# Attention scores from two rounded-float32 parts per operand, with two heads as row tiles of 64

**Profile.** How to read it: one execution, slowest core, us unless ns; L and a number is a source line. 1 busy time by engine, 2 the same in 40 slices (tenths; PEclk the granted TensorE clock), 3 DMA queues, 4 the chain that set the end, 5 groups by cost and what they waited for, 6 DMA issues and landing times.

```text
span 1138.4 us, 19676 instructions
## 1 busy us (share of the span) xinstructions
PE 1076.0 (95%) x5888; PEld 476.7 (42%) x5888; DVE 857.1 (75%) x1091; ACT 725.2 (64%) x1309; POOL 240.4 (21%) x185
## 2 busy tenths in 40 slices
PE   7989899989999999998998999899999999999996
PEld 6867222222222222222222222222223388878885
DVE  6569688868878887886887788688785257778776
ACT  5544677767767776776776777677777843344442
POOL 5865500000000000000000000000000265566643
PEclk9989899989999998998999999899999999999999
DMA  7572412133022121303303030330320322212111
GB/s 236 185 204 98 97 34 36 37 47 47 20 47 50 24 46 29 47 19 60 51 21 47 19 47 19 61 52 19 54 68 7 83 81 75 73 54 72 41 37 37
DMA packets 61521, 67.82 MB, mean 60 GB/s; under 512 B 11312, under 2 KB 46768, under 8 KB 61488
## 3 DMA queue, kind: packets, MB, share of 16 engines
q1 hardware_dynamic: 57248, 63.22, 24.6%
q10 hardware_dynamic: 4240, 4.19, 1.1%
HBM read 45.49 MB, written 21.50 MB: 59 GB/s over the span
## 4 chain that ended last, share of the span: by engine, by line
PE 70%; DVE 7%; issue 6%; DMA 5%; POOL 5%; ACT 4%; SPq 2%; ACTq 0%; DVEq 0%; POOLq 0%
PE ps L496 21%; PE ps L564 20%; PE ps L459 18%; DMA k_stack<-k_parts 4%; PE ps L655 4%; PE ps L531 2%; POOL f_lo L1304 2%; SPq L286 2%; DVE out_sb L1074 1%; DVE fused L1109 1%; PE ps L695 1%; ACT probs L767 1%; POOL y_n L1294 1%; ACT silu L863 1%; PE ps L588 1%
## 5 line engine op out<-in xcount | busy, mean ns | idle before, releaser
L939 DVE TENSOR_REDUCE mx<-ps 128x1 f32<-128x1024 f32 x512 | 608.1, 1219 | 157.4 <-PE ps L459 157.3
L767 ACT ACTIVATE probs<-ps 128x512 f32<-128x512 f32 x1024 | 556.7, 596 | 210.5 <-PE ps L496 209.4
L496 PE MATMUL ps<-q_stack,k_stack 99*128 99x512 bf16 x1024 | 398.8, 393 | 27.4 <-DMA k_stack<-k_parts 23.6
L459 PE MATMUL ps<-k_stack,q_stack 96*128 96x512 bf16 x1024 | 355.0, 389 | 5.4 <-issue 4.3
L496 PEld LDWEIGHTS ps<-q_stack,k_stack 99*128 99x128 bf16 x1024 | 99.5, 98 | 445.4 <-ACT probs L767 363.2
L564 PE MATMUL ps<-probs,v_ones 128*32 128x512 f32 x2048 | 278.7, 617 | 0.0
L1208 POOL COPY v_ones<-v_all 128x512 f32 (+1 forms) x16 | 9.8, 615 | 666.2 <-PE ps L564 666.2
L459 PEld LDWEIGHTS ps<-k_stack,q_stack 96*128 96x128 bf16 x1024 | 100.0, 99 | 77.1 <-issue 17.0
L1304 POOL TENSOR_TENSOR f_lo<-fused,f_hi 128x512 fp32r<-128x512 f32 x64 | 84.9, 1329 | 72.3 <-ACT f_hi L868 71.7
L868 ACT ACTIVATE f_hi<-fused 128x512 fp32r<-128x512 f32 x64 | 40.4, 632 | 77.2 <-DVE fused L1109 77.2
L1109 DVE SCALAR_TENSOR_TENSOR fused<-ps,su_sb,silu 128x512 f32<-128x512 f32 x64 | 47.3, 748 | 47.6 <-ACT silu L863 37.7
(11 more groups left out here) (89 smaller groups left out, 864.7 us busy)
## 6 DMA issues: line engine op xcount, KB each, us to landing
k_stack<-k_parts SPq DMA_DIRECT2D x96, 128.0 KB, 4.3
q_stack<-q_parts SPq DMA_DIRECT2D x192, 64.0 KB, 3.9
q_parts<-parts SPq DMA_DIRECT2D x16, 384.0 KB, 2.6
k_parts<-parts SPq DMA_DIRECT2D x16, 384.0 KB, 2.7
x_raw<-x_cols SPq DMA_DIRECT2D x8, 512.0 KB, 4.5
y_raw<-o_sb SPq DMA_DIRECT2D x128, 32.0 KB
y_in<-y_raw SPq DMA_DIRECT2D x16, 256.0 KB
r_in<-row_rinv SPq DMA_DIRECT2D x16, 256.0 KB
```

What stands on the lines that cost most here:

```text
L459: ins = nc.tensor.matmul(mscore[r % 2][:, half * NB:(half + 1) * NB], q_stack[p][0:STACK, qc, h, qt * P:(qt + 1) * P], k_stack[p][0:STACK, ...
L496: nc.tensor.matmul(score_bank(rt, h, last), k_stack[p][0:SHIFT, h, kt * P:(kt + 1) * P], q_stack[p][0:SHIFT, qc, h, :], start=True, stop=T ...
L767: nc.scalar.activation(probs[:, rt % 2, h, :], score_bank(rt, h, last), ACT.Exp, scale=SCALE)\
L939: nc.vector.tensor_reduce(out=mx[:, (r // MPC) % 2, r % MPC:r % MPC + 1], in_=mscore[r % 2], axis=AX.X, op=ALU.max).then_inc(mscore_free[r ...
```

**Timings so far.**

- time, median of 3 runs: 1133.63 us
- time of the profiled execution (its span): 1138.4 us
- mean granted TensorE clock: 0.969 of full speed
- PE busy (TensorE matmuls): 1076.0 us (95%), 5888 instructions
- PEld busy (TensorE weight loads): 476.7 us (42%)
- DVE busy (VectorE): 857.1 us (75%)
- ACT busy (ScalarE): 725.2 us (64%)
- POOL busy (GpSimd): 240.4 us (21%)
- chain that ended last, by engine: PE 70%, DVE 7%, issue 6%, DMA 5%, POOL 5%, ACT 4%
- the same chain, its first lines: PE L496 21% (scores), PE L564 20% (product with v), PE L459 18% (maxima), DMA of `k_stack` 4%

**Computes.**

```python
q, k, v = (proj(wq), proj(wk), proj(wv))          # x @ w.T, split into 16 heads of 16
q, k = apply_rope(q, k, sin, cos)                 # the first 8 of each 16 channels are rotated
att = jnp.einsum('bhqd,bhkd->bhqk', q, k) * (1.0 / math.sqrt(HD))
att = jax.nn.softmax(att, axis=-1)
y = jnp.einsum('bhqk,bhkd->bhqd', att, v)
...
x = _layernorm(x + attention(x))
x = _layernorm(x + ffn(x))                        # silu(x @ wg * sg) * (x @ wu * su), then @ wd * sd
```

**Change tried.** q and k are split into 2 parts of rounded float32 in place of 3 parts of bfloat16. A stack then has 3 terms of 16 rows (48), with 2 more rows for the maximum (50). Heads 0 and 1 of a group lie in partitions 0 to 63 and heads 2 and 3 in 64 to 127, and each matmul uses the row tile of its head. `MAX_HEAD` orders the maximum matmuls so that each stands next to a score matmul of the other half, one behind each score; before, one stood behind the first score, two behind the second, one behind the third and none behind the fourth. The splitting loses one rounding (ScalarE) and one subtraction for each tile; half of the low parts are now taken on VectorE, half on GpSimd. The ones in the stacks are set at the start for all rows. The load of `q_stack` is changed as that of `k_stack`. The diff, cut to its core:

```diff
-    PARTS = 3
-    TERMS_Q, TERMS_K = (0, 0, 1, 0, 2, 1), (0, 1, 0, 2, 0, 1)
+    PARTS = 2
+    TERMS_Q, TERMS_K = (0, 0, 1), (0, 1, 0)
     NT = len(TERMS_Q)
     STACK = NT * HD
     SHIFT = STACK + PARTS
+    ROWS = 64
+    HALVES = P // ROWS
+    HPH = G // HALVES
     SCALE = float(HD) ** -0.5
...
+    MAX_HEAD = (2, 0, 3, 1)
...
-    q_parts = nc.dram_tensor("q_parts", [BATCH * C, PARTS, T], bf16).ap()
-    k_parts = nc.dram_tensor("k_parts", [BATCH * C, PARTS, T], bf16).ap()
+    q_parts = nc.dram_tensor("q_parts", [BATCH * C, PARTS, T], fp32).ap()
+    k_parts = nc.dram_tensor("k_parts", [BATCH * C, PARTS, T], fp32).ap()
...
-        q_stack = [sb(f"q_stack{p}", [SHIFT, QC, G, CH], bf16) for p in range(2)]
-        k_stack = [sb(f"k_stack{p}", [SHIFT, G, T], bf16) for p in range(2)]
+        q_stack = [sb(f"q_stack{p}", [P, QC, HPH, CH], fp32r) for p in range(2)]
+        k_stack = [sb(f"k_stack{p}", [P, HPH, T], fp32r) for p in range(2)]
...
-        mx_rest = sb("mx_rest", [P, MPC], fp32)
-        mx_parts = sb("mx_parts", [P, P], bf16)
-        mx_rows = sb("mx_rows", [PARTS * MPC, P], bf16)
+        mx_parts = sb("mx_parts", [P, P], fp32r)
+        mx_rows = sb("mx_rows", [PARTS * MPC, P], fp32)
...
-            rest = sb_in(p1, "rest", [P, 4, CH], fp32)
-            parts = sb_in(p1, "parts", [P, 4, PARTS, CH], bf16)
+            parts = sb_in(p1, "parts", [P, 4, PARTS, CH], fp32r)
...
             def load_k(g, p, terms=range(NT)):
-                k_rows = k_parts[ds(g * G * HD, G * HD), :, :].rearrange("(h d) part t -> d part h t", d=HD)
+                k_rows = k_parts[ds(g * G * HD, G * HD), :, :]\
+                    .rearrange("(half h d) part t -> half d part h t", d=HD, half=HALVES)
+                sp.wait_ge(k_ones[p], 1)
                 for n in terms:
-                    sp.dma_start(k_stack[p][n * HD:(n + 1) * HD, :, :], k_rows[:, TERMS_K[n], :, :])\
-                      .then_inc(k_loaded[p], 16)
+                    for half in range(HALVES):
+                        at = half * ROWS + n * HD
+                        sp.dma_start(k_stack[p][at:at + HD, :, :].bitcast(fp32), k_rows[half, :, TERMS_K[n], :, :])\
+                          .then_inc(k_loaded[p], 16)
...
             def load_shift(c, rc):
 
                 p, qc = (rc // QC) % 2, rc % QC
                 sp.wait_ge(mx_copied, c + 1)
-                sp.dma_start(q_stack[p][STACK:SHIFT, qc, :, :].rearrange("a h q -> a (h q)"), mx_rows[:, :])\
-                  .then_inc(shift_loaded, 16)
+                for half in range(HALVES):
+                    at = half * ROWS + STACK
+                    sp.dma_start(q_stack[p][at:at + PARTS, qc, :, :].bitcast(fp32).rearrange("a h q -> a (h q)"),
+                                 mx_rows[half * MPC:(half + 1) * MPC, :]).then_inc(shift_loaded, 16)
...
+            def max_rows(r):
+
+                half, h = divmod(MAX_HEAD[r % G], HPH)
+                return slice(half * ROWS, half * ROWS + STACK), h
+
             def max_scores(i, r, half):
 
                 p, rg = (r // MPG) % 2, r % MPG
-                qc, h, qt = rg // MPC, (rg % MPC) // TPC, rg % TPC
+                qc, qt = rg // MPC, (rg % MPC) // G
+                at, h = max_rows(r)
                 if half == 0:
                     pe.wait_ge(mscore_free[r % 2], MPG * i + r // 2)
                 ins = nc.tensor.matmul(mscore[r % 2][:, half * NB:(half + 1) * NB],
-                                       q_stack[p][0:STACK, qc, h, qt * P:(qt + 1) * P],
-                                       k_stack[p][0:STACK, h, half * NB:(half + 1) * NB],
+                                       q_stack[p][at, qc, h, qt * P:(qt + 1) * P],
+                                       k_stack[p][at, h, half * NB:(half + 1) * NB],
                                        start=True, stop=True)
...
-                nc.tensor.matmul(score_bank(rt, h, last), k_stack[p][0:SHIFT, h, kt * P:(kt + 1) * P],
-                                 q_stack[p][0:SHIFT, qc, h, :],
+                half, hh = divmod(h, HPH)
+                at = slice(half * ROWS, half * ROWS + SHIFT)
+                nc.tensor.matmul(score_bank(rt, h, last), k_stack[p][at, hh, kt * P:(kt + 1) * P],
+                                 q_stack[p][at, qc, hh, :],
                                  start=True, stop=True).then_inc(score_full, 1)
...
-                    for h, halves in enumerate((((0, 0),), ((0, 1), (1, 0)), ((1, 1),), ())):
+                    for h, halves in enumerate((((0, 0),), ((0, 1),), ((1, 0),), ((1, 1),))):
                         if behind:
                             scores(t + 1, j + 1, h, last)
...
-                    def middle(a):
-                        act.wait_ge(rest_done[a], START + n + 1)
-                        nc.scalar.activation(parts[:, a, 1, :], rest[:, a, :], ACT.Copy).then_inc(mid_done[a], 1)
...
+                at = MAX_HEAD[r % G] * TPC + (r % MPC) // G
+                nc.vector.tensor_reduce(out=mx[:, (r // MPC) % 2, at:at + 1], in_=mscore[r % 2],
                                         axis=AX.X, op=ALU.max).then_inc(mscore_free[r % 2], 1)
+
...
-                dve.wait_ge(mx_step, 3 * c + 1)
-                nc.vector.scalar_tensor_tensor(out=mx_rest[:, :], in0=mx[:, rc % 2, :], scalar=-1.0,
-                                               in1=mx_part[0], op0=ALU.mult, op1=ALU.subtract)\
-                  .then_inc(mx_step, 1)
-                dve.wait_ge(mx_step, 3 * c + 2)
-                nc.vector.tensor_copy(mx_part[1], mx_rest[:, :]).then_inc(mx_step, 1)
-                dve.wait_ge(mx_step, 3 * c + 3)
-                nc.vector.tensor_tensor(mx_part[2], mx_rest[:, :], mx_part[1], ALU.subtract)\
+                dve.wait_ge(mx_step, c + 1)
+                nc.vector.scalar_tensor_tensor(out=mx_part[1], in0=mx_halves(rc), scalar=-1.0,
+                                               in1=mx_part[0].bitcast(fp32), op0=ALU.mult, op1=ALU.subtract)\
                   .then_inc(mx_split, 1)
...
-                    def take_rest(a):
+                    def low_plain(side):
+                        a = 2 * side + 1
                         dve.wait_ge(hi_done[a], n + 1)
-
-                        dve.wait_ge(lo_done[a], START + n)
-                        src = p1_bank[4 * (a // 2) + 2] if a % 2 else roped[:, a // 2, :]
-                        nc.vector.tensor_tensor(rest[:, a, :], src, parts[:, a, 0, :], ALU.subtract)\
-                          .then_inc(rest_done[a], 1)
+                        nc.vector.tensor_tensor(parts[:, a, 1, :], p1_bank[4 * side + 2],
+                                                parts[:, a, 0, :].bitcast(fp32), ALU.subtract).then_inc(lo_done[a], 1)
...
-                    def low(a):
-                        pool.wait_ge(mid_done[a], n + 1)
-                        nc.gpsimd.tensor_tensor(parts[:, a, 2, :], rest[:, a, :], parts[:, a, 1, :],
-                                                ALU.subtract).then_inc(lo_done[a], 1)
+                    def low_rotated(side):
+                        a = 2 * side
+                        pool.wait_ge(hi_done[a], n + 1)
+                        nc.gpsimd.tensor_tensor(parts[:, a, 1, :], roped[:, side, :],
+                                                parts[:, a, 0, :].bitcast(fp32), ALU.subtract).then_inc(lo_done[a], 1)
```

More of the change, by code:

```diff
@@ L94, in build_attention_ffn_block @@
         ident_f = sb("ident_f", [P, P], fp32)
-        ident_b = sb("ident_b", [P, P], bf16)
         with ExitStack() as late:
@@ L171, in build_attention_ffn_block @@
         p1_bank = [bank[b % 4] for b in range(8)]
-        first_mx_t = bank[4 + 2 * ((FIRST_T + 1) % 2)].bitcast(bf16)
-        mx_part = [mx_parts[:, k * MPC:(k + 1) * MPC] for k in range(PARTS)]
+        first_mx_t = bank[4 + 2 * ((FIRST_T + 1) % 2)]
+        mx_part = [mx_parts[:, 0:PARTS * MPC].rearrange("p (half a m) -> p half a m", half=HALVES, a=PARTS)[:, :, k, :]
+                   for k in range(PARTS)]
         down_ps = ps[:, 0:2 * NB]
@@ L193, in build_attention_ffn_block @@
         hi_done = [sem(f"hi_done{a}") for a in range(4)]
-        rest_done = [sem(f"rest_done{a}") for a in range(4)]
-        mid_done = [sem(f"mid_done{a}") for a in range(4)]
         lo_done = [sem(f"lo_done{a}") for a in range(4)]
-        proj_read[2], proj_read[6] = rest_done[1], rest_done[3]
+        proj_read[2], proj_read[6] = lo_done[1], lo_done[3]
         v_copied = [proj_read[3], proj_read[7]]
@@ L204, in build_attention_ffn_block @@
         q_loaded = [[sem(f"q_loaded{p}_{qc}") for qc in range(QC)] for p in range(2)]
-        ones_done = sem("ones_done")
+        k_ones = [sem(f"k_ones{p}") for p in range(2)]
+        v_ones_done = [sem(f"v_ones_done{p}") for p in range(2)]
         v_ready = sem("v_ready")
@@ L238, in build_attention_ffn_block @@
         START = 1
-        from_start = [*proj_read[:2], *proj_read[4:6], *v_copied, *rest_done, *lo_done, *rope_added, *parts_stored,
```

(82 more changed lines are left out.)

7 lines of the change are left out of this document (1 added, 6 removed).

**Outcome.** Run time went up by 7.2%.

The changed kernel takes 1221.38 us, the median of 4 runs (1213.0 to 1235.02), against 1133.55 us before: 1.0718 times the time, with a 95% interval of 1.0643 to 1.0793. The ratio leaves out the run of 1235.02 us, whose granted clock was the lowest of the four (0.924), so it lies a little under the quotient of the medians. The profiled execution took 1216.15 us, with a span of 1214.0 us.

A forecast was written before the change was run, and what follows sets the result against it. The prediction took a closed TensorE-ScalarE loop of 2.88 us a step to bound attention. To 1138.4 us it added 59 - 18 - 10 = +31, and predicted 1165 us, 8 times in 10 within 1110 to 1205.

The forecast's parts named there:

- The loop: Attention step: a closed loop through TensorE and ScalarE accounts for all 2.88 us; other TensorE matmuls cost only on it.
- The price of the step: Attention step: longer weight loads, 0.09 us twice, plus 0.05 for the last maximum matmul; 0.23 a step, 59 us in all.
- the 28 us that were to come back: Whole kernel: time given back by shorter loads of k (18 us) and lighter projections (10 us).
- 18 us from the waits for the loads of k: Loads of k: descriptors twice as long at equal bytes shorten them, saving 18 us of waiting and slow clock.
- The 10 us from the projections: Projections: losing a rounding and half of GpSimd's 39.7 us of subtraction takes 10 us off the path.
- two other outcomes that the forecast weighed: Attention: loads hide and pairs overlap, step 2.88, 1106 us; or no overlap, step gains about 0.4, past 1200. No separate chances.

**Why the prediction was right in its direction and wrong in its size.**

The main cause of the slowdown is that the operands of the score matmuls are now rounded float32. With everything else of the change kept, k's bytes included, and only the format put back to bfloat16, the kernel took 1150.1 us against 1221.4: 71 of the 88 us. The step makes 55 of the 71. (In that run the loads of q are half as large as well; this was not tested alone.)

- **The loop was right.** The forecast said that a closed loop fills the step: first score, two exponentials, fourth score, product with v, next first score. It measures 2.88 us before and 3.10 after, edge by edge. The kernel before with its maximum matmuls merely spread out one behind each score, so that one enters this loop, went from 1133.6 to 1176.3 us, although no matmul was added.
- **The price of the step was right, in part by luck.** Forecast: 0.09 us each for the weight loads of the first and the fourth score, 0.05 for the maximum matmul behind the fourth, 0.23 a step, 59 us. Measured: 0.11 and 0.12 us on the two edges, nothing for the maximum matmul (with it moved away that edge stayed at 0.43 us), 0.22 a step, 56 us in 256 steps. The two edges were put 0.05 us too low together and the matmul 0.05 too high, which cancels. The weight load takes 193 ns in place of about 98, and consecutive streams of 512 columns are 0.23 us apart in rounded float32 against 0.22 in bfloat16; in the rows of these two scores the load starts only when the wait for ScalarE ends, so both are paid there. In bfloat16 on the same row tiles the two edges are 0.42 and 0.32 us, as before the change. The Trainium skill, "TensorE: Matmul & The Clock Gate", section "Weight-path perf modes — Fast Weight Load (FWL) and DoubleRow", says that the fast weight load is for types other than FP32 and gives about 2 times. The ratio of the two durations here is about 2; that this is the fast weight load at work was not shown.
- **The step that failed is the 28 us that were to come back.** The forecast took 18 us from the waits for the loads of k and the slow clock after them, as rows twice as long at equal bytes should land sooner. They do not: 4.5 us from issue to landing against 4.3, and six of them are issued in 2.7 to 2.8 us as before. The waits of TensorE's matmuls for k went from 23.6 to 18.5 us, 5 and not 18, and not even that is due to shorter loads: with unchanged loads they were 16.0 us in the kernel before with its maxima spread out, and with the loads of the changed kernel they were 29.3 in the run that only moved the product with v. At six changes of group the wait and the slow clock together cost 34.4 us, against 35.2 before: hardly anything came back. What does shorten these waits is fewer bytes: with bfloat16 parts the loads land in 2.2 us, no wait is left, and the kernel takes 1102.4 us; the same kernel with k's bytes put back takes 1150.1.
- **The 10 us from the projections did not come either.** The forecast took them for the rounding and the subtractions that were saved. A chunk of the projections without maxima takes 11.08 us in place of 11.18: in the kernel before TensorE is recorded as busy through all of 20 to 60 us, so the subtractions did not lie on its path. The 24 PSUM banks of projections with maximum matmuls between them cost more, 2.24 us each in place of 1.83, where TensorE goes from 128 rows to a tile of 64 and back. In bfloat16 on tiles a bank and its maxima are 1.59 + 0.54 = 2.13 us, so most of this is not the format. The Trainium skill, "TensorEngine Tiling (Array Packing)", section "Key Properties", says that changing the tiling mode drains the engine; the trace fits that, and no run here tested it alone. The first product of 8 steps was copied out 8.5 us later than before; this varies, as in the run that only moved the product with v, with the same projections, it was 2.9 us later.
- **The clock was counted only as a gain.** The forecast let the slow clock shrink with the waits. In both traces the granted clock falls to its lower level after each wait for k at a change of group. It stayed there for some 3 to 7 us before and 7 to 10 in the changed kernel, but for 38 us after the last such wait, where a step took 4.62 us in place of 3.10: about 12 us lost (an estimate: 38 / 4.62 steps at 1.52 us). The time at half clock over the profiled executions is 134 us against 71 before. Why it stayed low for so long at this one place is open.

Between the two profiled spans lie 75.6 us. ScalarE copies the product with v out every 8 steps, 32 times, and by these times the 75.6 us are 8.5 up to the first copy; 51.6 for the longer step up to the 28th, less 0.8 at its six changes of group; 16.7 from there to the last copy, with the 38 us at half clock; and -0.3 behind it.

So the range ended at 1205 us because two gains were taken in full for which no row of the kernel before spoke: the landing of a load by row length, and a subtraction off TensorE's path. The step alone, 1133.6 + 59, would have been 1193 us. Of the two other outcomes that the forecast weighed, neither came out as told: the pair of row tiles did run at once, but the weight loads did not hide; and the time passed 1200 us although the pair overlapped.

**What to carry to other kernels.**

When ScalarE and TensorE hand two PSUM banks back and forth, write the loop down with its latencies and ask of each change which edge it touches: here half the contraction rows and real overlap of row tiles took nothing off, and 0.1 us of weight load on each of two edges cost 5% of the time. In these traces a matmul that started from a wait paid its longer weight load, so the operand format mattered there, hardly in consecutive streams (0.23 us apart against 0.22), and somewhat in pairs on two row tiles (0.34 against 0.23). What ran beside the fourth score in another row tile was free. Two bfloat16 parts on the same tiles, with half the bytes to load, gave 1102.4 us, with less precision. Before counting on shorter loads, look at what the landing time follows; here it followed the bytes.

**What the runs showed of the hardware that was not expected.**

- TensorE can sit at half clock for a long time while it is recorded as busy. With the changed kernel's maximum matmuls put back in their old order the clock was 0.50 in four stretches of 157 to 229 us, three of them after a wait for k, and the time was 1415.3 us. With each maximum matmul behind a score of its own half, so that the pair no longer runs at once, nearly all of phase 2, from 127 to 1448 us, ran at 0.50 and the kernel took 1718.2 us. The two differ from the changed kernel by one line each; what decides when the clock rises was not settled.
- Two rounded-float32 row tiles overlap less well in a row of pairs than bfloat16 ones: the second pair of scores and maxima starts 0.34 us after the first (506.52 to 506.86 us in the changed kernel) against 0.23 (502.52 to 502.75 in bfloat16), where a single stream takes 0.22 to 0.23.
